# A Householder tridiagonalization whose step runs in another order, with parts of it on ScalarE and GpSimd

**Trace summary.** One profiled execution on the slowest core, in us unless ns is written; L12 is line 12 of the kernel. 1 busy time (PEld: TensorE's weight loads), 2 busy tenths in 40 slices (PEclk: granted clock), 3 DMA queues, 4 the chain that ended last, 5 costly groups with the idle time before them and its releaser, 6 DMA issues. The chain is left out here.

```text
span 5047.2 us, 74717 instructions
## 1 busy us (share of the span) xinstructions
PE 3320.2 (66%) x21632; PEld 2329.3 (46%) x21632; DVE 4145.7 (82%) x23991; ACT 1192.6 (24%) x3560; POOL 275.7 (5%) x251
## 2 busy tenths in 40 slices
PE   4666665555555555666668476656774899849564
PEld 4566555555555555565533222323222466625432
DVE  7898898888888888777799999999898898342476
ACT  1212211222122221222233264444442111000000
POOL 0000000000000000000000032222220000000000
PEclk9955555555555555555578798888886799969766
DMA  2000000000000000000000000000000000000001
GB/s 68 2 2 2 2 2 1 1 1 1 1 1 1 1 1 1 1 1 1 1 1 1 1 1 1 1 1 1 1 1 0 1 1 1 1 0 0 0 0 33
DMA packets 14173, 17.49 MB, mean 3 GB/s; under 512 B 407, under 2 KB 10046, under 8 KB 13758
## 3 DMA queue, kind: packets, MB, share of 16 engines
q1 hardware_dynamic: 13758, 12.67, 0.9%
HBM read 8.47 MB, written 4.19 MB: 3 GB/s over the span
## 5 line engine op out<-in xcount | busy, mean ns | idle before, releaser
L1098 DVE SCALAR_TENSOR_TENSOR lanes<-lanes,rows,poly 128x60 f32<-128x60 f32 x2560 | 603.1, 282 | 11.2 <-DVE poly L1117 2.0
L1106 DVE SCALAR_TENSOR_TENSOR poly<-poly,off,lanes 128x60 f32<-128x60 f32 x2560 | 597.6, 270 | 0.0
L590 PE MATMUL totals<-pp_sum,ones 128*128 128x2 f32 x768 | 225.2, 363 | 411.5 <-DVE pp_sum L424 411.5
L540 PE MATMUL row_e<-vwv 128*128 128x2 f32 (+30 forms) x988 | 301.6, 396 | 217.5 <-DVE x_parts L449 217.5
L551 PEld LDWEIGHTS product<-x_parts,A_parts 128*128 128x128 bf16 x11136 | 405.4, 111 | 42.9 <-DVE A_parts L362 42.9
L590 PEld LDWEIGHTS totals<-pp_sum,ones 128*128 128x128 f32 x768 | 192.2, 311 | 450.5 <-DVE pp_sum L424 450.5
L551 PE MATMUL product<-x_parts,A_parts 128*128 128x3 bf16 x11136 | 360.0, 167 | 41.9 <-DVE A_parts L362 41.9
L540 PEld LDWEIGHTS row_e<-vwv 128*128 128x128 f32 x988 | 258.5, 322 | 231.7 <-issue 231.6
L905 PE MATMUL both_signs<-signs,identb 128*128 128x480 bf16 x320 | 138.3, 432 | 323.5 <-PEq L65 323.2
L869 PE MATMUL gate_ps<-h_sb,u 128*128 128x512 f32 (+1 forms) x504 | 332.2, 771 | 8.9 <-ACT gate L986 8.9
L1004 ACT ACTIVATE signs<-poly 128x1080 bf16<-128x1080 f32 x160 | 176.4, 1103 | 599.6 <-ACTq L65 599.6
(11 more groups left out here) (493 smaller groups left out, 8229.4 us busy)
## 6 DMA issues: line engine op xcount, KB each, us to landing
out_dram<-x_sb SPq DMA_DIRECT2D x4, 1024.0 KB, 7.3
adj_sb<-adj_dram SPq DMA_DIRECT2D x1, 1024.0 KB, 5.8
alpha<-L_gnn_alpha_train_dram SPq DMA_DIRECT2D x1, 256.0 KB
w<-L_gnn_Wg_dram SPq DMA_DIRECT2D x2, 64.0 KB
w<-L_gnn_W_dram SPq DMA_DIRECT2D x2, 64.0 KB
edge_row<-L_gnn_src_dram SPq DMA_DIRECT2D x1, 128.0 KB
edge_row<-L_gnn_dst_dram SPq DMA_DIRECT2D x1, 128.0 KB
x_sb<-x_dram SPq DMA_DIRECT2D x4, 0.5 KB, 10.6
```

What stands on the lines that cost most here:

```text
L540: pe.matmul(row_e[:, 0:2 * j].rearrange("p (j t) -> p j t", t=2), vwv[:, c, j % 2, 2:3].broadcast_to([P, P]), vwv[:, c, 2:2 + j, 1:3], sta ...
L590: pe.matmul(totals[:, 0:2], k.ones[:], pp_sum[:], start=True, stop=True).then_inc(dot_ready, 1)
L1098: pair(dve.scalar_tensor_tensor(out=term[:, way, :], in0=flat, scalar=rows[:, way, row:row + 1], in1=poly[:, b, way, s + 1, :], op0=ALU.su ...
L1106: pair(dve.scalar_tensor_tensor(out=poly[:, b, way, s + 2, :], in0=poly[:, b, way, s, :], scalar=off2[:, way, row:row + 1], in1=term[:, wa ...
```

**Old kernel.**

| what | value |
|---|---|
| median of 3 runs | 5050.77 us (5049.27 to 5051.17) |
| the profiled execution's own time | 5049.09 us |
| its span in the trace | 5047.2 us |
| VectorE (DVE) busy | 4145.7 us, 82% |
| TensorE matmul (PE), weight load (PEld) busy | 3320.2 us, 66%; 2329.3 us, 46% |
| ScalarE (ACT), GpSimd (POOL) busy | 1192.6 us, 24%; 275.7 us, 5% |
| mean granted TensorE clock | 0.686 of full speed |

**Task.**

```python
deg = jnp.sum(A, axis=0) + jnp.sum(A, axis=1) - jnp.diagonal(A)
d_inv_sqrt = jnp.where(deg > 0, jax.lax.rsqrt(deg), 0.0)
L_norm = d_inv_sqrt[:, None] * (jnp.diag(deg) - A) * d_inv_sqrt[None, :]
_, U = jnp.linalg.eigh(L_norm)
agg = jnp.einsum('mn,bnd->bmd', U.T, features)
...
```

**Change tried.** The step computes the same quantities in another order. The row of the old pairs, all but the newest two, is made one step ahead and summed in VectorE's part after the dot products' sum; the newest two pairs' elements are put by ScalarE beside the sums for the coefficients, so that the coefficients' matmul broadcasts them too. TensorE takes the norm first, then half of the matrix product, the coefficients, and the other half. The first bf16 part of x is a ScalarE copy, the other two parts, the scaled x and `side` are made by GpSimd.

```diff
         on_pairs = sb("x_on_pairs", [P, C, 2 * NB])
-        on_pairs_sum = sb("x_on_pairs_sum", [P, 2 * NB])
+        on_pairs_sum = sb("x_on_pairs_sum", [P, 2 * NB + 4])
+        ae_terms = sb("ae_terms", [P, C, 5])
...
-                if j and n > 1:
-                    dve.wait_ge(row_ready, row - row // NB)
-                    mark(scaled(prod_e[:, c0:C, 1:1 + 2 * j], row_e[:, 0:2 * j]), "prod_e")
                 dve.wait_ge(root_ready, row + 1)
                 mark(dve.reciprocal(q, root[:]), "q")
-                dve.wait_ge(column_ready, row + 1)
                 mark(dve.tensor_scalar(sgn, alpha, 0.0, 0.5, ALU.is_ge, ALU.subtract), "sgn")
-                if j and n == 1:
-                    dve.wait_ge(row_ready, row - row // NB)
-                    mark(scaled(prod_e[:, c0:C, 1:1 + 2 * j], row_e[:, 0:2 * j]), "prod_e")
                 after("q")
                 mark(dve.scalar_tensor_tensor(out=q2, in0=q, scalar=s, in1=root[:], op0=ALU.mult, op1=ALU.add), "q2")
-                if j:
-                    after("prod_e")
-                else:
+                if j == 0:
                     dve.wait_ge(panel_kept, row // NB)
-                mark(dve.tensor_reduce(ae, prod_e[:, c0:C, 0:1 + 2 * j], AX.X, ALU.add), "ae", row)
+                    dve.wait_ge(column_ready, row + 1)
+                    mark(dve.tensor_reduce(ae, prod_e[:, c0:C, 0:1], AX.X, ALU.add), "ae", row)
...
-                    mark(scaled(prod[:, c0:C, 0:2 * j], coef[:, 0:2 * j]), "prod")
+                    mark(scaled(prod[:, c0:C, 0:2 * j], 0, j, coef[:, 0:2 * j]), "prod")
+                    mark(scaled(ae_terms[:, c0:C, 1:1 + 2 * new], j - new, new, coef[:, 2 * j:2 * j + 2 * new]), "ae_new")
                     after("prod")
                     mark(dve.tensor_reduce(corr, prod[:, c0:C, 0:2 * j], AX.X, ALU.add), "corr")
+                    after("ae_new")
+                    mark(dve.tensor_reduce(ae, ae_terms[:, c0:C, 0:1 + 2 * new], AX.X, ALU.add), "ae", row)
...
-                mark(dve.tensor_scalar(inv_mask[:, c0:C], mask, inv_nb, None, ALU.mult), "inv_mask")
...
+                    mark(dve.tensor_tensor(y[:, c0:C], y[:, c0:C], corr, ALU.add), "whole", row)
...
-                after("inv_mask")
-                mark(dve.scalar_tensor_tensor(out=x_scaled[:, c0:C], in0=x, scalar=tau, in1=inv_mask[:, c0:C], op0=ALU.mult,
-                                              op1=ALU.mult), "x_scaled")
-                if n > 1:
-                    after("y")
-                mark(dve.tensor_tensor(y_scaled[:, c0:C], whole, inv_mask[:, c0:C], ALU.mult), "y_scaled")
-                mark(dve.scalar_tensor_tensor(out=side[:, c0:C], in0=ae, scalar=nb, in1=whole, op0=ALU.mult, op1=ALU.add), "side")
+                    pos["whole", row] = pos["pp", row]
+                if not last and j >= 2:
+                    rows_made[0] += 1
+                    dve.wait_ge(row_ready, rows_made[0])
+                    mark(scaled(prod_e[:, c0:C, 1:1 + 2 * (j - 1)], 0, j - 1, row_e[:, 0:2 * (j - 1)]), "prod_e", row + 1)
+                after("whole", row)
+                mark(dve.scalar_tensor_tensor(out=y_scaled[:, c0:C], in0=whole, scalar=inv_nb, in1=mask, op0=ALU.mult,
+                                              op1=ALU.mult), "y_scaled")
+                if not last:
+                    dve.wait_ge(column_ready, row + 2)
+                    if j >= 2:
+                        after("prod_e", row + 1)
+                    mark(dve.tensor_reduce(ae_terms[:, c0:C, 0], prod_e[:, c0:C, 0:1 + 2 * max(j - 1, 0)], AX.X, ALU.add),
+                         "ae_old", row + 1)
                 after("y_scaled")
                 mark(dve.scalar_tensor_tensor(out=y_scaled[:, c0:C], in0=e_next, scalar=-DELTA, in1=y_scaled[:, c0:C],
                                               op0=ALU.mult, op1=ALU.add), "y_kept")
                 after("y_kept")
-
-                def next_x(out):
-                    return dve.scalar_tensor_tensor(out=out, in0=x_scaled[:, c0:C], scalar=v1, in1=y_scaled[:, c0:C],
-                                                    op0=ALU.mult, op1=ALU.subtract)
-
+                dve.wait_ge(scaled_ready, row + 1)
                 dve.wait_ge(dot_ready, row + 1)
-                mark(next_x(x_next), "x", row + 1)
+                mark(dve.scalar_tensor_tensor(out=x_next, in0=x_scaled[:, c0:C], scalar=v1, in1=y_scaled[:, c0:C],
+                                              op0=ALU.mult, op1=ALU.subtract), "x", row + 1)
                 dve.wait_ge(half_ready, row + 1)
                 mark(dve.scalar_tensor_tensor(out=k2, in0=nb, scalar=v2, in1=v1, op0=ALU.mult, op1=ALU.add), "k2")
                 if n >= 3:
                     after("x", row + 1)
                     mark(dve.tensor_tensor(xx[:, :, c0:C], vwv[:, c0:C, there, 1:3].rearrange("p c t -> p t c"),
                                            x_next.unsqueeze(1).broadcast_to([P, 2, n]), ALU.mult), "xx")
+                    after("xx")
+                    mark(dve.tensor_reduce(xx_sum[:], xx[:, :, c0:C], AX.X, ALU.add), "xx", row + 1)
+                dve.wait_ge(side_ready, row + 1)
                 after("k2")
                 mark(dve.scalar_tensor_tensor(out=w, in0=vt_half[:, c0:C], scalar=k2, in1=side[:, c0:C], op0=ALU.mult,
                                               op1=ALU.subtract), "w", row)
-                if n > 1:
-                    mark(next_x(x_parts[:, c0:C, 0]), "x0")
-                if n >= 3:
-                    after("xx")
-                    mark(dve.tensor_reduce(xx_sum[:], xx[:, :, c0:C], AX.X, ALU.add), "xx", row + 1)
-                if n > 1:
-                    after("x0")
-                    mark(dve.tensor_tensor(x_parts[:, c0:C, 1], x_next, x_parts[:, c0:C, 0], ALU.subtract), "x1")
-                    mark(dve.tensor_tensor(x_rest[:, c0:C], x_next, x_parts[:, c0:C, 0], ALU.subtract), "x_rest")
-                    after("x_rest")
-                    mark(dve.tensor_tensor(x_parts[:, c0:C, 2], x_rest[:, c0:C], x_parts[:, c0:C, 1], ALU.subtract),
-                         "x2", row + 1)
+                if not last:
+                    after("w", row)
+                    x_on_pairs = on_pairs[:, c0:C, 0:2 * j + 2] if n > 1 else on_pairs_sum[:, 0:2 * j + 2].unsqueeze(1)
+                    mark(dve.tensor_tensor(x_on_pairs.rearrange("p c (j t) -> p c j t", t=2), vwv[:, c0:C, 2:3 + j, 1:3],
+                                           x_next.unsqueeze(2).unsqueeze(3).broadcast_to([P, n, j + 1, 2]), ALU.mult),
+                         "on_pairs", row + 1)
                 if n > 1 and not last:
-                    mark(dve.tensor_tensor(on_pairs[:, c0:C, 0:2 * j + 2].rearrange("p c (j t) -> p c j t", t=2),
-                                           vwv[:, c0:C, 2:3 + j, 1:3],
-                                           x_next.unsqueeze(2).unsqueeze(3).broadcast_to([P, n, j + 1, 2]), ALU.mult), "on_pairs")
-                    after("on_pairs")
+                    after("on_pairs", row + 1)
                     mark(dve.tensor_reduce(on_pairs_sum[:, 0:2 * j + 2], on_pairs[:, c0:C, 0:2 * j + 2].rearrange("p c f -> p f c"),
                                            AX.X, ALU.add), "on_pairs", row + 1)
...
+            for p, base, steps, c0 in panels:
+                n = C - c0
+                pool.wait_ge(opened, p + 1)
+                link(pool.memset(x_rest[:], 0.0))
+                for j in range(steps):
+                    row = base + j
+                    here, there = j % 2, 1 - j % 2
+                    x, x_next = vwv[:, c0:C, here, 1], vwv[:, c0:C, there, 1]
+                    nb, whole = off_panel[:, j:j + 1], (y[:, c0:C] if n > 1 else corr_ae[:, 0, c0:C])
+                    pool.wait_ge(dve_did, pos["tau", row])
+                    link(pool.tensor_scalar(x_scaled[:, c0:C], x, tau, inv_nb, ALU.mult, ALU.mult))
+                    pool.tensor_tensor(x_scaled[:, c0:C], x_scaled[:, c0:C], below[:, c0:C, row + 1], ALU.mult)\
+                        .then_inc(scaled_ready, 1)
+                    pool.wait_ge(dve_did, pos["ae", row])
+                    link(pool.tensor_tensor(side[:, c0:C], corr_ae[:, 1, c0:C], nb.broadcast_to([P, n]), ALU.mult))
+                    pool.wait_ge(dve_did, pos["whole", row])
+                    pool.tensor_tensor(side[:, c0:C], side[:, c0:C], whole, ALU.add).then_inc(side_ready, 1)
+                    if n > 1:
+                        pool.wait_ge(x0_ready, row + 1)
+                        link.start(pool.tensor_tensor(x_parts[:, c0:C, 1], x_next, x_parts[:, c0:C, 0], ALU.subtract))
+                        link(pool.tensor_tensor(x_rest[:, c0:C], x_next, x_parts[:, c0:C, 0], ALU.subtract))
+                        pool.tensor_tensor(x_parts[:, c0:C, 2], x_rest[:, c0:C], x_parts[:, c0:C, 1], ALU.subtract)\
+                            .then_inc(parts_ready, 1)
...
-            def coefs(j, c0):
-                if c0 == C - 1:
```

(137 more changed lines are left out.)

**After the run.** Change in run time: -2.5%.

| | kernel before | changed kernel |
|---|---|---|
| median | 5050.77 us | 4922.02 us (3 runs, 4920.12 to 4925.79) |
| ratio | 1 | 0.9747, 95% interval 0.9725 to 0.9769 |
| span of the profiled execution | 5047.2 us | 4918.4 us |

A forecast was written before the change was run, and what follows sets the result against it. The prediction took a serial chain of 510 steps, not an engine's throughput, as the bound; savings of 28 (n = 4), 45 (n = 3), 19 (n = 2) and 6 us (n = 1) sum to 98, giving 4950 us, between 4885 and 5025.

The forecast's parts named there:

- n = 4: Householder steps with n = 4: 48-matmul product, estimated 1.6 us, starts little earlier and becomes the limit; 0.22 us a step, 28 us.
- The norm, n = 3: Steps with n = 3: norm's weight load and sum start without waiting, 0.42 us; about 0.35 us a step kept, 45 us.
- the newest pairs: Term on each step's path: two small VectorE instructions added, one leaves; estimated cost +0.08 us.
- n = 2: Steps with n = 2: VectorE's wait for the row before the reciprocal goes, about 0.23 us less 0.08; 19 us over 128 steps.
- n = 1: Steps with n = 1: little is on the path; 0.05 us a step saved, 6 us.
- the strongest way to the other side: GpSimd hand-overs cost 0.3 to 0.4 us each, n = 3 and 2 gains vanish: about 5075 us; slower given 0.12.

**Why the prediction was right in its outcome and missed at n = 4: two paths to one reciprocal.**

**Main cause.** The changed kernel is 128.75 us faster (4922.02 against 5050.77 us). 118 of that lie in the 510 Householder steps, mainly because the reciprocal of the root comes earlier in them: in the mean over a block's steps, without the first and last of each panel, 1.63 us behind the new x and not 2.14 for n = 4, 1.60 and not 2.08 for n = 3, 1.63 and not 2.01 for n = 2, 1.20 and not 1.26 for n = 1. It starts at the later of two paths, over the norm on TensorE and the root, and over VectorE's own instructions in order, and the change shortened both. Lengthening one alone is enough to lose: with the row's matmul back ahead of the norm the kernel took 5075.82 us, with the row's products, and their sum, put ahead of the root 5008.92, with the parts of x back on VectorE 4968.18. The losses, 154, 87 and 46 us, are together over twice the gain, as is to be expected where the later of two sets the time. Not all of that is undoing: in the first run the norm came later than even in the kernel before (1.28 us behind x in the mean and not 1.12, an estimated 40 us over 248 steps), and in the second the sum stood ahead of the root, which was behind the reciprocal before. Without those 40 us, and without the second run, the other two still lose 160 us, more than the gain. The norm first in the kernel before, with the row's products moved out of its way behind the reciprocal, gave 27 us.

**The norm, n = 3: right.** The forecast took 0.42 us from the norm's start and gave 0.08 back for the newest pairs: 0.35 us a step, 45 us. The trace has 0.43 for the norm and 0.10 for the pairs, and steps of 4.62 us for 4.97; the block of n = 3 gained 41.0 us.

**VectorE ahead of the root: not in the sum.** The forecast priced the early norm as if VectorE were free to use it. That held only because the change also took five instructions out of VectorE's line ahead of the reciprocal: the four for the parts of x, and the row's products with the wait for them. (The row's sum stood behind the reciprocal.) The forecast's sum came out near the measured one for n = 3 since, after the change, VectorE ends about 0.2 us ahead of the root there (950.72 against 950.90 us); it named no such condition. Two runs show what the condition is worth for n = 3: with the parts of x back on VectorE that block takes 16.3 us more, with the row's products and sum ahead of the root 26.0.

**n = 4: the step that failed.** The forecast said that the matrix product, 48 matmuls with the parts of x made by way of ScalarE and GpSimd, starts only a little earlier than now and becomes the limit, so that 0.22 us a step are left, 28 us. It gained 39.8 us, 0.31 a step. One step before, then the same step after:

```profile
298.19 0.23 DVE L449 SCALAR_TENSOR_TENSOR vwv<-x_scaled,totals,y_scaled 128x4 f32<-128x4 f32 x1
...
300.29 1.57 PEld L551 LDWEIGHTS product<-x_parts,A_parts 128*128 128x128 bf16 x48
```

```profile
283.70 0.23 DVE L449 SCALAR_TENSOR_TENSOR vwv<-x_scaled,totals,y_scaled 128x4 f32<-128x4 f32 x1
...
284.93 0.80 PE L573 MATMUL product<-x_parts,A_parts 128*128 128x3 bf16 x24
...
286.02 0.81 PE L573 MATMUL product<-x_parts,A_parts 128*128 128x3 bf16 x24
...
287.20 0.16 DVE L414 TENSOR_TENSOR v_y_ae<-product,v 128x12 f32<-128x12 f32 x1
```

The product starts 1.23 us behind x, before 2.10: the parts were ready before too, but on TensorE the product stood behind the row, the norm and the coefficients. It ends at 286.83 us, 0.37 ahead of its reader, so it is not the limit. The limit that the forecast feared does exist in the old order on TensorE: with the norm first and the product still behind the row, the norm and the coefficients, VectorE stood idle for the product for 11.5 us, and the block of n = 4 gained nothing (2.1 us lost). In the changed kernel half of the product goes ahead of the coefficients; that order was not tried by itself. The reciprocal waits for the root in the first two thirds of a panel there, and in the last third for VectorE's own line, with no idle time ahead of it.

**n = 2 and n = 1: right in kind, too small.** The forecast had 19 and 6 us, the blocks gained 24.7 and 12.9. For n = 2 the wait for the row, which held VectorE up ahead of the reciprocal, is gone as forecast: one step's reciprocal went from 1.94 to 1.63 us behind x, 0.31 and not 0.23. In the mean over the block it came 0.38 earlier, and the step became 0.20 shorter, so 0.18 was given back, where the forecast had 0.08 for the newest pairs: two terms were too small, and their errors partly cancel. Left out was that the norm itself starts earlier for both, 0.28 us behind x and not 0.34. For n = 1 that is half of the 0.11 us a step; the other half lies behind the reciprocal, where the row's products left the stretch up to the dot products. In the run that put the row's matmul behind the matrix product it is back at 0.34, and the block of n = 1 takes 8.2 of its 12.9 us back, though VectorE holds the reciprocal up there by 0.04 us at most.

**GpSimd's hand-overs: the strongest way to the other side fell.** The prediction saw the kernel at 5075 us if each cost 0.3 to 0.4 us. In the step after with n = 3, ScalarE's copy ends at 949.79 us and GpSimd starts at 949.87; its first pair ends at 950.21 and the dependent one starts at 950.30; that ends at 950.50 and TensorE loads at 950.55. So 0.05 to 0.09 us each.

**10.4 us lie where nothing was changed, and their cause is open.** From the end of the tridiagonalization to the end of the program, one line before and one after (length, then busy us and instructions by engine):

```profile
2516.60:5047.20 2530.60, 1782.02 (x5790) 920.59 (x5790) 2011.10 (x8809) 665.55 (x876) 265.97 (x236) 0.82 0.01 2
```

```profile
2398.20:4918.40 2520.20, 1776.58 (x5790) 915.88 (x5790) 2011.12 (x8809) 666.25 (x876) 266.31 (x236) 0.83 0.01 2
```

The same instructions and the same busy time on VectorE, 10.4 us less idle. Some 4.9 us of it lie ahead of five instructions that clear `poly` at the start of a sweep for the eigenvalues: VectorE was idle there for 6.5 us before, three times for 1.7 to 2.0 us without a wait that the profile shows, and for 1.6 us after. With the norm first alone in the code of before this part took 2530 us too, and that idle time was 6.2 us; with the variants of the changed code it took 2517 to 2524 us. So it goes with the code that runs earlier; why was not tried. Without it the tridiagonalization gained 118 us, where 98 were forecast.

**What to carry to other kernels.**

In a serial step that an in-order engine feeds, write down for each joint all the paths that meet there, with their times from one start, and price a change by the later of them: an early result is worth only as much as its reader is free to take it. Before pricing a stage that is moved to other engines, look at what it stood behind in its reader's queue, for that may be the larger part of its time. And check the gain by undoing one part at a time: losses that add up to more than the gain show that the parts need each other.

**What the runs showed of the hardware that was not expected.**

GpSimd's work next to VectorE lengthens some of VectorE's instructions a little. The groups by shape of the products of x with the pairs, 60 elements wide (count, busy us, mean ns), before, after, and with the parts of x back on VectorE:

```profile
L476 DVE TENSOR_TENSOR x_on_pairs<-vwv 128x60 f32<-128x60 f32 x8 | 1.7, 215 | 0.0
```

```profile
L466 DVE TENSOR_TENSOR x_on_pairs<-vwv 128x60 f32<-128x60 f32 x8 | 1.9, 238 | 0.3
```

```profile
L475 DVE TENSOR_TENSOR x_on_pairs<-vwv 128x60 f32<-128x60 f32 x8 | 1.7, 214 | 0.0
```

23 ns more while GpSimd makes the parts of x at the same time, and none without that. The Trainium skill, "SBUF — State Buffer", section "Who interferes with whom", says that a VectorE instruction with two SBUF inputs contends with a GpSimd instruction that reads SBUF; by that, the trace agrees, at 238 against 215 ns.

A matmul that waits for one sum starts 0.05 us behind the sum's end in the changed kernel (949.96 to 950.01 us), and 0.11 where TensorE had made no row between the step's dot products and its norm (1001.85 to 1001.96); two waits for ScalarE then stand directly ahead of it in the program. Which of the two does it was not tried.
